# Biases folded into weight matrices, a cubic inverse root on VectorE and a new order of the work, in a two-layer transformer kernel

## Chip, cores and metric

One core of a Trainium2 chip runs the whole program. The metric is device time in microseconds (us) of one execution. A core has five engines with instruction queues of their own: PE (TensorE, matmuls), DVE (VectorE), ACT (ScalarE), POOL (GpSimd) and SP (which here only starts DMAs).

## What is computed

The input is 8192 tokens of 128 numbers (32 sequences of 256). Two layers follow each other; each is x + attention(xn) + mixture(xn), with xn the layer norm of x. Cut to what matters:

```python
# layer 0, attention: over the 16 heads of one token
q = xn @ Wq + bq
kv = (xn @ Wdown + bdown) @ Wup + bup
att = softmax(rope(q) . rope(k) / sqrt(8)) @ v
out = att @ Wout + bout
# layer 0, mixture: 8 experts, the best 2 of each token, and a shared expert
y = sum_e w[e] * ((silu(x @ w_gate[e]) * (x @ w_up[e])) @ w_down[e]) + shared
# layer 1, attention
h = ln(xn, ln_conv_g, ln_conv_b);  x = xn + causal_conv(h, 4 taps, 4 groups) + conv_b
h = ln(x, ln_attn_g, ln_attn_b);   q, k, v = h @ Wq + bq, h @ Wk + bk, h @ Wv + bv
x = x + (cumsum(cumsum(q)/n * k)/n) * v
x = x + gelu(ln(x) @ Wb + bb) @ Wu + bu
# layer 1, mixture: 14 experts with biases, the best 2 of each token, gelu
```

## The kernel before

Tokens lie on the 128 partitions, 128 to a tile, 4 tiles (512 tokens) to a chunk: 16 chunks. The layer norm runs over batches of up to four chunks: `norm` on DVE takes the statistics (L1450, L1453), then an inverse square root is found without a table, by a bit trick and three Newton steps. For some batches and for the attention of layer 1 in most pairs of chunks, `inverse_root` runs on DVE (L1415 to L1420, three instructions a step); for the others on POOL (L915 to L921). ACT or DVE then scales the rows.

Layer 0's attention works chunk by chunk: PE transposes xn (`x_feature`), `att_qkv` (L1127) multiplies by the joint matrix `wqkv`, and DVE does the products and sums over heads (`score` L1598, `sum` L1602, `weight` L1619, `out` L1628: four wide instructions of each kind per chunk), with the exponentials on ACT (L1317). The shared expert is `shared_gate` (L1157), `shared_up` (L1165), `shared_down_of` (L1146).

Layer 1's attention is a chain of 23 steps for a pair of chunks (`chain`, k from 0 to 22, u the chunk of the pair): k = 1 transposes, k = 2 is the convolution (L1188, L1194), k = 6 to 9 the joint product for q, k and v (L1204, L1206), k = 10 and 12 the running means, k = 3 and 13 norms on DVE, k = 16 to 21 the wide layer. Pairs 0, 1, 2, 3, 4 and 6 use one set of buffers, 5 and 7 another, which layer 0's attention uses before.

The mixtures are routed in five routes: chunks 0 to 7 and 8 to 15 of layer 0, and chunks 0 to 7, 8 to 12 and 13 to 15 of layer 1. For each route PE makes logits, DVE ranks them (`route`, `place`), POOL scatters the rows to DRAM in the order of the experts (L962), PE and ACT work through blocks of 256 rows (78 blocks in layer 0, 85 in layer 1: `x_block` L987, `gate_block` L1066, `up_block` L1075 in layer 0, `down_block` L1098), ACT sends results to DRAM, and POOL gathers them back (L975) for `mix` on DVE (L1645).

A bias is added by a matmul of its own: three bfloat16 rows that sum to the bias, on partitions 0, 32 and 64, against a matrix of ones. There is one behind each joint product of layer 0 (64, L1128) and of layer 1 (64, L1206), and one before each convolution (16, L1188) and each shared output (16, L1141). POOL splits the biases at the start (L887 to L892):

```python
nc.tensor.matmul(bank[:, 0:QKV], ones_h[0:PART_ROWS, :], bias(R_QKV0, QKV),
                 start=False, stop=True).then_inc(qkv_done, 1)
```

The order of each engine's work is not written out. `plan` lists some 540 stages for DVE, 1085 for PE and 1120 for ACT, with their needs, a cost and a place (`ATT_AT`, `CHAIN_AT`, `BLOCKS_AT`, ... ); `Plan.walk` runs through them as if each stage took its cost, and `orders` goes forward and backward three times and keeps the order that came out shortest. The engines then execute that order strictly, each its own queue; a stage that has to wait holds up all behind it on its engine.

## Time and profile before

| | |
|---|---|
| three runs, median (lowest to highest) | 1217.07 us (1215.84 to 1218.33) |
| the profiled execution, its own time | 1215.93 us |
| its span from first to last instruction | 1214.1 us |
| mean granted TensorE clock, as a share of full | 0.921 |
| busy share PE, DVE, ACT, POOL | 84%, 88%, 53%, 56% |

The span is covered by instructions of the five engines; the 1.8 us between span and time lie outside of what the trace shows. A row of a timeline gives start, duration, engine, line of the code, operation, output and input, their shapes, and in brackets how long the engine was idle before it and what ended that. PE's durations overlap (a matmul starts before the last one has drained), so its rate is read from start to start.

### The profile page before, as it was taken

How to read it: one execution, taken by the hardware profiler on the slowest of the kernel's cores; microseconds unless marked ns; L12 is line 12 of the kernel's file. 1: busy time of each engine (PE TensorE's matmuls, PEld its weight loads, DVE VectorE, ACT ScalarE, POOL GpSimd, SP SyncE). 2: the span in 40 equal slices, each digit the busy share in tenths (PEclk: the TensorE clock that was granted, in tenths of full speed). 3: DMA queues.
4: the chain of work that ended last, by engine and by line, in shares of the span. 5: the costliest groups of instructions: out<-in, count | busy, mean ns of one | idle time of the engine just before them, and what ended most of it. 6: DMA issues, size and time to landing. Idle time of an engine off the chain costs nothing.

```text
span 1214.1 us, 18813 instructions
## 1 busy us (share of the span) xinstructions
PE 1021.8 (84%) x5699; PEld 781.1 (64%) x5699; DVE 1073.0 (88%) x1992; ACT 648.7 (53%) x1510; POOL 676.1 (56%) x704
## 2 busy tenths in 40 slices
PE   4766158999989899988918698899989899999996
PEld 3545136888768777666706365776777678866862
DVE  5698999999999899999999999989998999745725
ACT  3344125455354655466504547676667676666753
POOL 4188888881078761043878778300287725777425
PEclk9966779999999999999957898999899899999998
DMA  9970126775567343121112114874664778656862
GB/s 333 309 185 33 42 89 206 205 210 173 161 175 229 113 135 110 44 87 42 40 45 84 41 46 126 268 222 121 181 211 123 221 229 233 193 152 179 256 199 74
DMA packets 179779, 185.79 MB, mean 153 GB/s; under 512 B 23231, under 2 KB 136895, under 8 KB 179551
## 3 DMA queue, kind: packets, MB, share of 16 engines
q1 hardware_dynamic: 118191, 127.62, 35.5%
q0 software_dynamic: 16384, 33.59, 9.4%
q10 hardware_dynamic: 45104, 23.37, 6.6%
q8 instruction: 47, 0.77, 0.3%
q14 instruction: 53, 0.43, 0.1%
HBM read 128.98 MB, written 59.19 MB: 155 GB/s over the span
## 4 chain that ended last, share of the span: by engine, by line
DVE 50%; PE 24%; issue 12%; POOL 10%; ACT 3%; DMA 1%; POOLq 0%; DVEq 0%; ACTq 0%
DVE att_work L1628 8%; DVE att_work L1602 6%; DVE att_work L1619 6%; DVE att_work L1598 6%; POOL rows L975 6%; PE M L1098 5%; PE M L1066 4%; DVE act_b L1573 3%; POOL xs L962 2%; DVE x_all L1645 2%; PE C L1028 2%; DVE ch_stats L1684 1%; DVE stats L1450 1%; PE C L987 1%; DVE att_work L1615 1%
## 5 line engine op out<-in xcount | busy, mean ns | idle before, releaser
L975 POOL DMA_INDIRECT rows<-ys,pos_u x256 | 284.7, 1112 | 213.3 <-DMA ys<-yb 106.1
L962 POOL DMA_INDIRECT xs<-xn_all,pos_u x256 | 320.3, 1251 | 104.3 <-issue 76.7
L1098 PE MATMUL M<-w_ring,act_b 128*128 128x128 f32 x1304 | 186.4, 287 | 0.9 <-ACT xbT L1284 0.9
L1066 PE MATMUL M<-xbT,w_ring 128*128 128x128 f32 (+1 forms) x992 | 177.7, 317 | 11.1 <-ACT xbT L1284 9.4
L1098 PEld LDWEIGHTS M<-w_ring,act_b 128*128 128x128 f32 x1304 | 165.6, 195 | 26.8 <-issue 15.6
L1066 PEld LDWEIGHTS M<-xbT,w_ring 128*128 128x128 f32 x992 | 143.2, 197 | 34.9 <-ACT xbT L1284 15.3
L1598 DVE TENSOR_TENSOR att_work<-att_work 128x2048 f32<-128x2048 f32 x64 | 144.8, 2286 | 0.0
L1619 DVE TENSOR_TENSOR att_work<-att_work 128x2048 f32<-128x2048 f32 x64 | 144.8, 2285 | 0.0
L1602 DVE TENSOR_REDUCE att_work<-att_work 128x256 f32<-128x2048 f32 x64 | 144.6, 2278 | 0.0
L1628 DVE TENSOR_REDUCE att_work<-att_work 128x128 f32<-128x2048 f32 x64 | 142.7, 2251 | 0.1
L1294 ACT ACTIVATE act_b<-M,w_ring 128x128 f32<-128x128 f32 x340 | 97.0, 368 | 51.3 <-PE M L1066 50.6
L1304 ACT COPY yb<-M 128x256 f32<-128x256 f32 x163 | 61.0, 374 | 114.2 <-PE M L1098 108.9
L1075 PE MATMUL M<-xbT,w_ring 128*128 128x256 f32 x312 | 83.8, 391 | 16.5 <-DVE act_b L1573 16.2
L1075 PEld LDWEIGHTS M<-xbT,w_ring 128*128 128x128 f32 x312 | 54.0, 192 | 29.4 <-DVE act_b L1573 23.7
L1289 ACT ACTIVATE act_b<-M 128x512 f32<-128x512 f32 x78 | 46.6, 597 | 42.8 <-PE M L1066 42.2
L1284 ACT COPY xbT<-M 128x256 f32<-128x256 f32 x163 | 61.8, 379 | 14.4 <-PE M L987 14.3
L1127 PE MATMUL A<-wqkv,att_work 128*128 128x384 f32 x128 | 57.6, 534 | 11.5 <-DVE att_work L1588 10.0
L987 PE MATMUL M<-sm,xb 128*128 128x128 f32 x326 | 63.7, 278 | 2.6 <-DMA xb<-xs 1.7
L987 PE MATMUL C<-sm,chain_work 128*128 128x128 f32 x192 | 32.9, 305 | 35.8 <-ACT chain_work L1349 23.2
L1573 DVE TENSOR_TENSOR act_b<-act_b,M 128x512 f32<-128x512 f32 x78 | 52.9, 678 | 6.5 <-PE M L1075 6.5
L902 POOL MEMSET starts<- 128x248 f32 (+3 forms) x4 | 1.4, 338 | 102.0 <-DVE pos_u L1544 102.0
L1331 ACT COPY att_work<-A 128x384 f32<-128x384 f32 x64 | 30.6, 480 | 48.2 <-PE A L1128 47.8
(282 smaller groups left out, 2003.0 us busy)
## 6 DMA issues: line engine op xcount, KB each, us to landing
w_ring<-packed SPq DMA_DIRECT2D x170, 289.0 KB
xb<-xs SPq DMA_DIRECT2D x163, 128.0 KB
ys<-yb ACTq DMA_DIRECT2D x163, 128.0 KB
w_ring<-wgu SPq DMA_DIRECT2D x78, 256.0 KB
xs<-rows SPq DMA_DIRECT2D x17, 640.0 KB, 8.6
w_ring<-wd SPq DMA_DIRECT2D x78, 128.0 KB
x_all<-x SPq DMA_DIRECT2D x8, 512.0 KB, 11.8
xs<-xn_all,pos_u POOLq DMA_INDIRECT x256, 2.3
```

Of the source, the lines that this page charges most:

```text
L962: pool.indirect_dma_start(xs[ROUTES[r][2]], bass.IndirectOffsetOnAxis(ap=pos_u[:, s, t:t + 1], axis=0), xn_all[:, t, :], None).then_inc(sc ...
L975: pool.indirect_dma_start(rows[:, n % ROWS_RING, t, s, :], None, ys[r], bass.IndirectOffsetOnAxis(ap=pos_u[:, s, at:at + 1], axis=0))\
L987: last = nc.tensor.transpose(bank[:, t * P:(t + 1) * P], tile, ident)
L1066: last = nc.tensor.matmul(M1[:, f * BT + s * n:f * BT + (s + 1) * n], weights(slot, layer, s)[:, f * P:(f + 1) * P], xbT[:, b % 2, s * n:( ...
L1075: last = nc.tensor.matmul(M2[:, f * BT:(f + 1) * BT], w_ring[:, slot, F + f * P:F + (f + 1) * P], xbT[:, b % 2, :], start=True, stop=True)
L1098: last = nc.tensor.matmul(bank[:, t * D:(t + 1) * D], act_b[:, b % 2, f, t * P:(t + 1) * P], down[:, f * D:(f + 1) * D], start=(layer == 0 ...
L1294: last = nc.scalar.activation(act_b[:, b % 2, f, s * P:(s + 1) * P], M1[:, f * BT + s * P:f * BT + (s + 1) * P], ACT.Gelu, bias=weights(b ...
L1573: v.tensor_tensor(now, now, M2[:, :].rearrange("p (f t) -> p f t", f=HALVES), ALU.mult)\
L1598: made[t % 2] = L.mark(v.tensor_tensor(prod[t % 2], q, k, ALU.mult))
L1602: summed[t % 2] = L.mark(v.reduce_sum(score[:, t, :, :], prod[t % 2], axis=AX.X))
L1619: made[t % 2] = L.mark(v.tensor_tensor(prod_v[t % 2], p, w, ALU.mult))
L1628: summed[t % 2] = L.mark(v.reduce_sum(att[:, t, :].rearrange("p (h d) -> p h d", d=DH), prod_v[t % 2], axis=AX.X))
```

## The change

Layer norm output has mean zero over its 128 features. So if 1 is added to each feature, x + 1 times a matrix is x times the matrix plus the sum of each column; the columns are shifted so that they sum to the bias. ACT adds the 1 while it copies the transposed rows out of PSUM (`x_feature`; k = 1 and 5 of `chain`, which lose their gain and shift there). The gains go into the matrices. `shape` on PE makes eight products against matrices filled with 1/128, `shape` on DVE subtracts or adds them in four instructions; `means` on DVE prepares two of the matrices in three. The bias matmuls of L1128, L1206 and L1188 are gone; the one of the shared output (L1141) stays, and POOL splits only its bias. `inverse_root` on DVE takes seven instructions after the guess's two, in place of nine.

The planner's costs are changed in places, attention's second halves have places of their own (`OUT_AT`), and 34 numbers (`SHAKES`) each shift the stages of a stretch a little and let the walk run again from there; the last order is used. The diff, cut (the remaining numbers of the places, `shaken`, which draws the shifts, and other costs left out):

```diff
+ROOT_PART = 0.375 ** 0.2
...
-ATT_AT = (241, -36, 1615, 742, 1311, 712, 478, 1140, 262, 338, 666, 1155, 1091, -445, 1725, 951)
+ATT_AT = (-439, 91, 485, 619, 790, 385, 789, 1018, 849, 1126, 860, 1088, 841, -835, 1485, 1656)
+OUT_AT = (-433, 90, 491, 669, 742, 410, 794, 1026, 852, 1132, 882, 1140, 847, -791, 1578, 1662)
+SHAKES = (350219, 5545083, 6202360, 10431106, 10922084, 13962980, 16489141, 20607021, 21177189, 25017904, 27187710,
...
+        for number in SHAKES:
+            begun = {key: x - self.stages[key][0] for key, x in ended.items()}
+            ended, found = forth(self.shaken(begun, latest(ended), max(ended.values()), number))
+        return found
...
+                    p.stage("DVE", "shape", ("means",), 0.8, ROUTE_AT[0] - 1, ("DVE", ("norm", 0, 0)))
+                    p.stage("DVE", "shape", ("shape",), 2.6, ROUTE_AT[0], ("PE", ("shape",)))
...
+            p.stage("PE", "prep", ("shape",), 4.8, at, (("ACT", ("prep",)), 5.0), ("DVE", ("means",)))
...
-                p.stage("PE", "att", ("qkv", ahead, t), 0.83, at + 2 + t, need, ("ACT", ("xT", ahead)),
+                p.stage("PE", "att", ("qkv", ahead, t), 0.5, at + 2 + t, need, ("DVE", ("shape",)), ("ACT", ("xT", ahead)),
                         ("DVE", ("hid", c, 1)))
...
-                L.link(g.tensor_copy(bias_parts[0:1, :], bias_row[0:1, :]))
-                L.link(g.tensor_tensor(bias_row[0:1, :], bias_row[0:1, :], bias_parts[0:1, :], ALU.subtract))
-                L.link(g.tensor_copy(mid_row[0:1, :], bias_row[0:1, :]))
+                nc.gpsimd.memset(less_row[0:1, :], -MEAN).then_inc(row_ready, 1)
+                rest = bias_row[0:1, R_BOUT:R_BOUT + D]
+                L.link(g.tensor_copy(bias_parts[0:1, :], rest))
+                L.link(g.tensor_tensor(rest, rest, bias_parts[0:1, :], ALU.subtract))
+                L.link(g.tensor_copy(mid_row[0:1, :], rest))
                 g.tensor_copy(bias_parts[32:33, :], mid_row[0:1, :])
-                L.link(g.tensor_tensor(bias_row[0:1, :], bias_row[0:1, :], mid_row[0:1, :], ALU.subtract))
-                g.tensor_copy(bias_parts[64:65, :], bias_row[0:1, :]).then_inc(bias_ready, 1)
+                L.link(g.tensor_tensor(rest, rest, mid_row[0:1, :], ALU.subtract))
+                g.tensor_copy(bias_parts[64:65, :], rest).then_inc(bias_ready, 1)
...
+            nc.gpsimd.memset(mean0, MEAN).then_inc(constants, 1)
...
+            def shape():
+                pe.wait_ge(prep_act, 1)
+                pe.wait_ge(row_ready, 1)
+                pe.wait_ge(means_ready, 1)
+                pe.wait_ge(w_shared, 32)
+                qkv1 = sm[:, S_WQ1:S_WQ1 + QKV]
+                nc.tensor.matmul(M0[:, 0:QKV], mean0, wqkv[:, :], start=True, stop=False)
+                nc.tensor.matmul(M0[:, 0:QKV], less_row[0:1, :], bias_row[0:1, R_QKV0:R_QKV0 + QKV],
+                                 start=False, stop=True)
+                nc.tensor.matmul(M1[:, :], mean0, shared_gu[:, :], start=True, stop=True)
+                nc.tensor.matmul(M2[:, 0:QKV], mean1, qkv1, start=True, stop=False)
+                nc.tensor.matmul(M2[:, 0:QKV], mean0[0:1, :], bias_row[0:1, R_QKV1:R_QKV1 + QKV],
+                                 start=False, stop=True)
+                conv, last = sm[:, S_CONV:S_CONV + TAPS * D], (TAPS - 1) * D
+                nc.tensor.matmul(AY[:, 0:last], mean_conv, conv[:, 0:last], start=True, stop=True)
+                nc.tensor.matmul(AY[:, last:], mean_conv, conv[:, last:], start=True, stop=False)
+                nc.tensor.matmul(AY[:, last:], mean0[0:1, :], bias_row[0:1, R_CONV:R_CONV + D], start=False, stop=True)\
+                    .then_inc(shape_done, 1)
...
-                    pe.wait_ge(bias_ready, 1)
+                    pe.wait_ge(shaped, 1)
...
-                nc.tensor.matmul(bank[:, 0:QKV], xT[:, t * P:(t + 1) * P], wqkv[:, :], start=True, stop=False)
-                nc.tensor.matmul(bank[:, 0:QKV], ones_h[0:PART_ROWS, :], bias(R_QKV0, QKV),
-                                 start=False, stop=True).then_inc(qkv_done, 1)
+                nc.tensor.matmul(bank[:, 0:QKV], xT[:, t * P:(t + 1) * P], wqkv[:, :], start=True, stop=True)\
+                    .then_inc(qkv_done, 1)
...
+                if c == 0:
+                    pe.wait_ge(bias_ready, 1)
                 nc.tensor.matmul(AY[:, :], ones_h[0:PART_ROWS, :],
-                                 bias(R_BOUT, D).unsqueeze(1).to_broadcast([PART_ROWS, TILES, D]),
+                                 bias_parts[:, :].unsqueeze(1).to_broadcast([PART_ROWS, TILES, D]),
...
-                    nc.tensor.matmul(bank[:, :], ones_h[0:PART_ROWS, :],
-                                     bias(R_CONV, D).unsqueeze(1).to_broadcast([PART_ROWS, TILES, D]),
-                                     start=True, stop=False)
...
-                                                    start=False, stop=(t == TILES - 1 and tap == TAPS - 1))
+                                                    start=(tap == 0), stop=(tap == TAPS - 1))
...
-                                     sm[:, S_WQ1:S_WQ1 + QKV], start=True, stop=False)
-                    nc.tensor.matmul(bank[:, 0:QKV], ones_h[0:PART_ROWS, :], bias(R_QKV1, QKV),
-                                     start=False, stop=True).then_inc(q1_done[lane][u], 1)
+                                     sm[:, S_WQ1:S_WQ1 + QKV], start=True, stop=True)\
+                        .then_inc(q1_done[lane][u], 1)
...
-                nc.scalar.copy(xT, A1[:, :]).then_inc(xT_copied, 1)
+                nc.scalar.activation(xT, A1[:, :], ACT.Copy, bias=1.0).then_inc(xT_copied, 1)
...
-                                                    ACT.Identity, scale=col(C_GCONV), bias=col(C_BCONV))
+                                                    ACT.Copy, bias=1.0)
...
+                    if k == 5:
+                        last = nc.scalar.activation(m.hT[u], bank[:, :], ACT.Copy, bias=1.0)
...
-                for _ in range(ROOT_STEPS):
-                    L.link(v.tensor_tensor(step, y, y, ALU.mult))
-                    L.link(v.scalar_tensor_tensor(step, step, -0.5, v_eps, ALU.mult, ALU.mult))
-                    L.link(v.scalar_tensor_tensor(y, step, 1.5, y, ALU.add, ALU.mult))
+                L.link(v.tensor_tensor(step, y, y, ALU.mult))
+                L.link(v.scalar_tensor_tensor(step, step, -0.5 * ROOT_PART, v_eps, ALU.mult, ALU.mult))
+                L.link(v.scalar_tensor_tensor(y, step, 1.5 * ROOT_PART, y, ALU.add, ALU.mult))
+                L.link(v.tensor_tensor(step, y, y, ALU.mult))
+                L.link(v.tensor_tensor(step, step, v_eps, ALU.mult))
+                L.link(v.scalar_tensor_tensor(step, step, -10 / 3 * ROOT_PART ** 2, step, ALU.add, ALU.mult))
+                L.link(v.scalar_tensor_tensor(y, step, 5.0 * ROOT_PART ** 4, y, ALU.add, ALU.mult))
...
+            def means():
+                dve.wait_ge(w_small, 48)
+                dve.wait_ge(constants, 2)
+                L.link(v.tensor_tensor(less_cols, cv[:, C_BCONV:C_BATTN + 1:2], cv[:, C_GCONV:C_GATTN + 1:2], ALU.subtract))
+                v.tensor_scalar(mean_conv, mean0, less_cols[:, 0:1], None, ALU.mult)
+                v.tensor_scalar(mean1, mean0, less_cols[:, 1:2], None, ALU.mult).then_inc(means_ready, 1)
+            def shape():
+                dve.wait_ge(shape_done, 1)
+                qkv1, conv = sm[:, S_WQ1:S_WQ1 + QKV], sm[:, S_CONV:S_CONV + TAPS * D]
+                v.tensor_tensor(wqkv[:, :], wqkv[:, :], M0[:, 0:QKV], ALU.subtract)
+                v.tensor_tensor(shared_gu[:, :], shared_gu[:, :], M1[:, :], ALU.subtract)
+                v.scalar_tensor_tensor(qkv1, qkv1, cv[:, C_GATTN:C_GATTN + 1], M2[:, 0:QKV], ALU.mult, ALU.add)
+                v.scalar_tensor_tensor(conv, conv, cv[:, C_GCONV:C_GCONV + 1], AY[:, :], ALU.mult, ALU.add)\
+                    .then_inc(shaped, 1)
```

Three places of the orders. `chain_work` and `rows` hold small vectors early in the program, M0, M1, M2, AY, A0, A1, C0 and C1 are PSUM banks.

First, PE behind the logits of the first route, before:

```order
L987 MATMUL C0<-sm,xn_all 128x128 x4
L1028 MATMUL C1<-sm,chain_work 128x8 x8
L1127 MATMUL A1<-wqkv,att_work 128x384
L1128 MATMUL A1<-bias_parts,ones_h 128x384
L1127 MATMUL A0<-wqkv,att_work 128x384
L1128 MATMUL A0<-bias_parts,ones_h 128x384
L1127 MATMUL A1<-wqkv,att_work 128x384
L1128 MATMUL A1<-bias_parts,ones_h 128x384
```

and now:

```order
L1062 MATMUL C0<-sm,xn_all 128x128 x4
L1123 MATMUL C1<-sm,chain_work 128x8 x8
L1086 MATMUL M0<-wqkv,rows 128x384
L1087 MATMUL M0<-chain_work,rows 128x384
L1089 MATMUL M1<-shared_gu,rows 128x512
L1090 MATMUL M2<-sm,rows 128x384
L1091 MATMUL M2<-chain_work,rows 128x384
L1094 MATMUL AY<-sm,rows 128x384
L1095 MATMUL AY<-sm,rows 128x128
L1096 MATMUL AY<-chain_work,rows 128x128
L1135 MATMUL C0<-chain_work,before_h 128x256
L1136 MATMUL C1<-chain_work,ones_h 128x256
L1224 MATMUL A1<-wqkv,att_work 128x384
```

The eight products of `shape` and the ranks of the first route (L1040 and L1041, now L1135 and L1136) stand ahead of the first joint products, which stood directly behind the logits before.

Second, DVE behind the first route's weights: statistics of the third batch (chunks 8 to 11), then the first scores, before:

```order
L1450 BN_STATS stats<-x_all 128x6 x8
L1406 MEMSET idle 128x1
L1450 BN_STATS stats<-x_all 128x6 x8
L1406 MEMSET idle 128x1
L1453 BN_AGGR mv_all<-stats 128x2 x16
L1588 TENSOR_TENSOR att_work<-att_work,A0 128x512
L1598 TENSOR_TENSOR att_work<-att_work 128x2048 x2
```

and now:

```order
L1568 BN_STATS stats<-x_all 128x6 x8
L1503 MEMSET idle 128x1
L1568 BN_STATS stats<-x_all 128x6 x8
L1503 MEMSET idle 128x1
L1571 BN_AGGR mv_all<-stats 128x2 x16
L1503 MEMSET idle 128x1
L1568 BN_STATS stats<-x_all 128x6 x8
L1503 MEMSET idle 128x1
L1568 BN_STATS stats<-x_all 128x6 x8
L1503 MEMSET idle 128x1
L1571 BN_AGGR mv_all<-stats 128x2 x16
L1706 TENSOR_TENSOR att_work<-att_work,A0 128x512
L1716 TENSOR_TENSOR att_work<-att_work 128x2048 x2
```

The fourth batch's statistics, which stood behind three of the first chunk's four score stages, follow directly upon the third's.

Third, PE around the first transposes of pair 0 (into C0 and C1), with the blocks of layer 0 (M0 to M2) around them, before:

```order
L987 MATMUL M0<-sm,xb 128x128 x2
L1075 MATMUL M2<-xbT,w_ring 128x256 x2
L1157 MATMUL A1<-att_work,shared_gu 128x512
L1098 MATMUL M0<-w_ring,act_b 128x128 x4
L1066 MATMUL M1<-xbT,w_ring 128x256 x2
L1165 MATMUL A0<-att_work,shared_gu 128x512
L987 MATMUL C0<-sm,chain_work 128x128 x4
L987 MATMUL C1<-sm,chain_work 128x128 x4
L987 MATMUL M0<-sm,xb 128x128 x2
L1075 MATMUL M2<-xbT,w_ring 128x256 x2
```

and now:

```order
L1263 MATMUL A0<-att_work,shared_gu 128x512
L1195 MATMUL M0<-w_ring,act_b 128x128 x4
L1163 MATMUL M1<-xbT,w_ring 128x256 x2
L1062 MATMUL M0<-sm,xb 128x128 x2
L1255 MATMUL A1<-att_work,shared_gu 128x512
L1172 MATMUL M2<-xbT,w_ring 128x256 x2
L1263 MATMUL A0<-att_work,shared_gu 128x512
L1062 MATMUL C0<-sm,chain_work 128x128 x4
L1062 MATMUL A1<-sm,xn_all 128x128 x4
L1195 MATMUL M0<-w_ring,act_b 128x128 x4
L1062 MATMUL C1<-sm,chain_work 128x128 x4
L1289 MATMUL C0<-sm,chain_work 128x128 x16
```

One more block's up product (L1075, now L1172) and the shared expert's second half (A1, A0) have come ahead of the transposes. On DVE, between the statistics of layer 1's first batch and the instruction that needs the next up product behind those transposes, there stand now four scores, four sums, two mixes, a weighting and a chain's norm, where there were three scores and three sums (with the smaller work between them some 42 us by the durations of the trace, in place of some 22).

## Rows read from the trace of the kernel before

**Rows 1.** The page: busy time of each engine, share of the span, instructions.

```profile
PE 1021.8 (84%) x5699; PEld 781.1 (64%) x5699; DVE 1073.0 (88%) x1992; ACT 648.7 (53%) x1510; POOL 676.1 (56%) x704
```

**Rows 2.** Busy time by stretch: PE, PEld, DVE, ACT, POOL, granted clock, DMA share, GB/s.

```profile
600.00:630.00 30.00, 10.49 (x61) 7.94 (x60) 29.28 (x43) 5.96 (x10) 23.90 (x21) 0.59 0.16 42
...
960.00:990.00 30.00, 30.00 (x193) 23.07 (x192) 29.83 (x22) 24.48 (x58) 15.24 (x13) 1.00 0.75 222
...
1050.00:1080.00 30.00, 29.53 (x175) 22.53 (x174) 8.09 (x37) 17.36 (x45) 22.98 (x24) 1.00 0.52 156
```

**Rows 3.** The chain that ended last, its last part: start us, us, what.

```profile
1169.61 1.10 PE M L1098 x8
...
1171.15 3.13 DMA ys<-yb
...
1204.17 3.65 DMA rows<-ys,pos_u
```

**Rows 4.** Timeline of DVE: start, us, instruction, [idle before <-releaser].

```profile
114.23 0.42 DVE L1495 TENSOR_REDUCE few<-chain_work 128x32 f32<-128x256 f32 x1 [3.38 <-ACT chain_work L1272]
...
387.05 0.29 DVE L1450 BATCH_NORM_STATS2 stats<-x_all 128x6 f32<-128x128 f32 x1
...
414.44 0.69 DVE L1573 TENSOR_TENSOR act_b<-act_b,M 128x512 f32<-128x512 f32 x1 [5.38 <-PE M L1075]
...
807.58 0.69 DVE L1615 TENSOR_REDUCE att_work<-att_work 128x32 f32<-128x512 f32 x1 [4.14 <-ACT att_work L1317]
...
927.79 0.69 DVE L1615 TENSOR_REDUCE att_work<-att_work 128x32 f32<-128x512 f32 x1 [3.01 <-ACT att_work L1317]
```

**Rows 5.** Timeline of DVE, two steps of the first inverse root.

```profile
16.24 0.18 DVE L1418 TENSOR_TENSOR newton<-rstd_all 128x16 f32<-128x16 f32 x1
...
16.86 0.17 DVE L1418 TENSOR_TENSOR newton<-rstd_all 128x16 f32<-128x16 f32 x1
```

**Rows 6.** Timeline of DVE, first routing.

```profile
42.63 0.42 DVE L1495 TENSOR_REDUCE few<-chain_work 128x32 f32<-128x256 f32 x1 [8.98 <-ACT chain_work L1272]
...
49.67 0.69 DVE L1588 TENSOR_TENSOR att_work<-att_work,A 128x512 f32<-128x512 f32 x1 [1.15 <-ACT att_work L1337]
51.07 0.42 DVE L1523 COPY chain_work<-C 128x256 f32<-128x256 f32 x1 [0.71 <-PE C L1041]
```

**Rows 7.** Timeline of PE, first products of the first attention.

```profile
42.04 1.63 PE L1127 MATMUL A<-wqkv,att_work 128*128 128x384 f32 x2
...
45.38 0.84 PE L1127 MATMUL A<-wqkv,att_work 128*128 128x384 f32 x2
```

**Rows 8.** The chain that ended last, 915 to 932 us.

```profile
915.93 0.65 PE A L1127 x2
916.57 0.17 PE A L1128
...
921.68 0.22 PE AY L1141
```

**Rows 9.** Timeline of PE, one block of the second mixture to the next.

```profile
1132.17 0.28 PE L1092 MATMUL M<-w_ring,ones_h 3*128 3x256 bf16 x1
...
1134.58 0.28 PE L1092 MATMUL M<-w_ring,ones_h 3*128 3x256 bf16 x1
```

**Rows 10.** Timeline of PE: first transposes of pair 0 and of the last batch.

```profile
410.08 0.63 PE L987 MATMUL C<-sm,chain_work 128*128 128x128 f32 x4 [3.43 <-ACT chain_work L1349]
...
1011.64 0.63 PE L987 MATMUL A<-sm,xn_all 128*128 128x128 f32 x4 [0.68 <-DVE xn_all L1476]
```

**Rows 11.** Timeline of DVE: last batch of statistics, end of a chain.

```profile
1004.53 0.29 DVE L1450 BATCH_NORM_STATS2 stats<-x_all 128x6 f32<-128x128 f32 x1 [0.16 <-DVE x_all L1582]
...
1016.02 0.68 DVE L1697 TENSOR_TENSOR chain_work<-chain_work,C 128x512 f32<-128x512 f32 x1
```

**Rows 12.** Timeline of POOL: first gather of chunks 8 on, first scatter of route 2.

```profile
573.09 2.73 POOL L975 DMA_INDIRECT rows<-ys,pos_u  x1 [12.68 <-DMA ys<-yb]
...
636.00 1.02 POOL L962 DMA_INDIRECT xs<-xn_all,pos_u  x1 [0.15 <-issue]
```

186 lines of the change are left out of this document (119 added, 67 removed).

## The prediction

> **What bounds the kernel now.** I read the page's busy shares first [rows 1]: DVE 88%, PE 84%, the others far less. Neither alone explains the span, so the view by stretches comes next [rows 2]. It shows two regimes. Up to about 1004 us DVE is busy nearly without a break (29.83 of 30 us in the stretch from 960), while PE may stand idle, as in the stretch from 600 (10.5 us of 30). From there on DVE has little to do (8.09 of 30 us from 1050) and PE is busy throughout. The border is the statistics of the last batch, at 1004.53 [rows 11], whose logits PE begins at 1011.64 [rows 10]. The chain that ended last says what closes the program [rows 3]: the last block's product ends at 1170.71, its result takes 3.13 us to DRAM, then POOL starts 24 gathers one behind the other, the last lands at 1207.8, and one mix and its store are left. So the time is: DVE's in-order work and its waits up to 1004; PE's work from there to the last block; some 43 us of ending that the change does not touch. I make the sum in these parts. Outside the start and the tail, DVE's waits of over 1 us are four: 3.38, 5.38, 4.14 and 3.01 us, 15.9 in all [rows 4].
>
> **Part by part.**
>
> *Inverse roots on DVE.* Two steps of the same instruction stand 0.62 us apart [rows 5], three instructions a step, 0.207 us each; two fewer save 0.41 us a call. Up to the last batch's logits there are 13 calls: five norms, two second roots, three pairs of the chain with two each. The one of the second batch lies beside PE's logits of the first route, which DVE is waiting for anyway (8.98 us idle [rows 6]). Twelve are on the path: **-5.0 us**. The seven behind it lie in the tail, partly beside PE; I count them as nothing, and as -2.9 at best.
>
> *Shaping the matrices.* The eight products have 2688 columns in all, seven times the 384 of a joint product. Such a product takes 0.65 us from start to start at full rate [rows 8], twice that where the first ones stand now: 1.63 us at 42.04, but 0.84 at 45.38 [rows 7], one level of the clock and then the other. So 4.6 to 9.1 us from 42.04; with the change of level where it is now, 3.3 us go at half rate and the end is near 48.2. That is hidden by the first routing on DVE, which runs from 42.63 to 48.52 (49.67 less the 1.15 idle [rows 6]). If the slow level lasted throughout, the end would be at 51.2 and DVE would stand 2.7 us. DVE's four instructions: the nearest row is 0.69 us for 512 elements out of PSUM [rows 6], two have 512 and two 384, some 2.5 us. They fill waits that are there now: 0.71 us for the ranks and 1.15 for the shared expert [rows 6]. The hidden product that stood in between runs later, 0.69. Together +1.3 if PE is in time, +4.0 if not, and nothing below that, since the two waits they fill are already set against them. I take **+1.3**, the nearer to the rows. The three instructions of `means` and POOL's shorter splitting lie in the 8.98 us. If that cover were gone, `means` would cost 0.8.
>
> The Trainium skill, "TensorE: Matmul & The Clock Gate", part 1, says that the throttled state is the default and that activity releases the throttle. By that rule the shaping products, which keep PE as busy as the joint products they displace, bring the full level at the same time, and the term stays at +1.3; were it otherwise, it would be the +4.0.
>
> *Bias matmuls.* One of 384 columns costs PE 0.17 us in a packed stretch, one of 512 0.22 [rows 8]. 128 and 16 of them go: 25 us of PE, most of it before 1004, where DVE decides and PE has room. There it is worth only what it takes from DVE's waits, below. In the tail lie 24 of the one and 6 of the other: -5.4.
>
> *The new order, up to the last batch.* The end of one chain and the next one's clearing have moved ahead of the last statistics: two instructions of 0.68 [rows 11], **+1.4**. As to the four waits: the first, for the second route's logits, should go, since its statistics are taken about 17 us earlier (second place of the orders). The second arises because PE stands at the transposes of pair 0 (3.43 us idle [rows 10]) with an up product behind them that DVE needs: from the statistics at 387.05 [rows 4] to that transpose it is 23 us, and DVE had 22 us of other work; now it has 42 (third place). The last two are waits for an exponential that ACT reaches late because PE's blocks and bias matmuls hold it up. Ahead of the last batch PE now has 64 + 40 + 10 bias matmuls (19.9 us) less, and three blocks, which stand behind it now. So all four can go: **-15.9**. An order that is new has waits of its own. The old one had these four, so the ends for new ones are 0 and 15.9; I take **+3.0**, the smallest of those known, since PE, the one waited for in three of the four, has become freer.
>
> *The tail.* A block of layer 1 takes PE 2.41 us [rows 9]. Three more, +7.2, less 5.4 of biases: **+2.0**, rounded up. ACT's copies are shorter or the same and lie beside PE; I cost them at nothing, and PE covers them.
>
> Sum: -5.0 + 1.3 + 1.4 - 15.9 + 3.0 + 2.0 = -13.2 us, or 1202.7 against the profiled execution's 1215.93. The median of the runs lies 1.1 above that one, so **1204** against 1217.07. With the ends of the unknowns: -19.1 (no new waits, roots in the tail counted) to +2.4 (new waits as long as the old and PE slow at the start), 1198 to 1219.
>
> **Rivals.** (A measurement of this kernel can tell some 0.2%, 2.4 us, from no change.)
>
> *The waits only move.* A new order's waits add up to what the old one's did: -0.3 us, 1217, no change. For it: the old order came from the same kind of walk. Against it: each of the four has its reason, and it is gone.
>
> *Route 2 starts late: slower.* Three gather stages, six transfers, now stand ahead of the first scatter of layer 1's first route on POOL, which is busy without a pause there; its 40 gathers take from 573.09 to 636.00 [rows 12], 1.57 us each, so 9.4 us. If DVE's ranks are ready before POOL is, the blocks of that route come 9.4 us late, and PE stands before them with pair 3's running means behind. It decides where the gathers do not begin earlier by as much. Alone, on top of my sum, it would give 1213; with waits that only move, 9.4 - 0.3, **1226**. Against it: blocks of layer 0 end earlier by the first two waits, 8.8 us, and now all of the pair's joint products stand ahead of PE's wait.
>
> *The tail shrinks too.* From 1011.64 to 1170.71 are 159 us, and PE's work there, each kind at its packed pitch like that of [rows 9], is some 152: 7 us are gaps. With these gone and no new waits before: -13.2 - 7 - 3 = -23, 1194.
>
> *The clock.* The granted clock was 0.59 where PE had 10 us of work in 30, and 1.00 where it had 30 [rows 2]. With fewer matmuls a stretch that now holds 1.00 could fall to 0.80: 25 us of work becomes 31, and with two such stretches nearly the whole gain, 12.5 us, is gone: 1216.5. Against it: nearly all that goes, goes out of dense stretches. The page named above would have the level follow activity, which speaks for it.
>
> **How the numbers follow.** Forecast 0.62, alone 1196 to 1213; waits only move 0.10; late start 0.08; shorter tail 0.13; clock 0.05; 0.02 for a slower one that I don't see. The range 1193 to 1219 leaves out the late start and the ends of the others, under 2 in 10. Faster by over 0.2%: forecast, shorter tail, and the lower halves of two cases at the border, 0.62 + 0.13 + 0.05 = 0.80. Within 0.2%: their middles, 0.09. Slower: the rest, 0.11.
>
> **What would show it.** In the new profile DVE's last batch of statistics should start at 992 to 995 instead of 1004.53; `place` of the first route within 2 us of 51.07; no wait of DVE over 2 us at the second route's maxima, at pair 0's first up product and at the weightings of chunks 12 and 14. From the last batch's logits to the end of the last block it should be 158 to 163 us, and 43 from there to the end. Seven root instructions of about 0.17 us a call, PE at most 1000 us busy. I am wrong if DVE shows a new wait of over 5 us before 1000, if the first scatter of route 2 comes later than 636, or if the last block ends later than 1165.

## The result and the profile after

| | before | after |
|---|---|---|
| median of four runs each (lowest to highest), us | 1217.7 (1215.84 to 1219.36) | 1209.4 (1205.32 to 1211.29) |
| ratio after to before, 95% interval | | 0.9936 (0.9916 to 0.9956) |
| the profiled execution, its own time and span, us | 1215.93, 1214.1 | 1205.32, 1203.5 |
| mean granted clock | 0.921 | 0.907 |

The change is faster by 8.3 us by the medians and by 0.64%, 7.8 us, by the ratio; 13 were forecast. The profiled execution of after is the fastest of its four, so its trace shows 10.6 us where the medians show 8.3. Single executions lie some 3 us to either side of their median, in larger sets more (35 of before: 1212.56 to 1223.79), and every trace below is a single execution.

The page of after, busy shares, beside [rows 1]: PE lost 128 + 16 bias matmuls and gained the shaping, 10.7 us less in all.

```profile
PE 1011.1 (84%) x5571; PEld 771.9 (64%) x5571; DVE 1064.8 (88%) x1959; ACT 651.2 (54%) x1518; POOL 666.4 (55%) x706
```

Timeline of DVE of after: start, us, instruction, [idle before <-releaser]. L1514 and L1520 are the first and the last of the seven instructions of one inverse root, L1613 at 41.23 is the start of the first routing, L1540 the first of the four shaping instructions, L1641 the first of `place`, L1763 a mix, L1568 the last batch's statistics.

```profile
16.72 0.17 DVE L1514 TENSOR_TENSOR newton<-rstd_all 128x16 f32<-128x16 f32 x1
...
17.98 0.17 DVE L1520 SCALAR_TENSOR_TENSOR rstd_all<-newton,rstd_all 128x16 f32<-128x16 f32 x1
...
41.23 0.42 DVE L1613 TENSOR_REDUCE few<-chain_work 128x32 f32<-128x256 f32 x1 [11.35 <-ACT chain_work L1366]
...
49.58 0.56 DVE L1540 TENSOR_TENSOR wqkv<-wqkv,M 128x384 f32<-128x384 f32 x1 [2.46 <-PE AY L1096]
...
51.83 0.42 DVE L1641 COPY chain_work<-C 128x256 f32<-128x256 f32 x1
...
346.23 2.31 DVE L1763 SCALAR_TENSOR_TENSOR x_all<-rows,w_pair,x_all 128x128 f32<-128x128 f32 x8 [2.04 <-DMA rows<-ys,pos_u]
...
384.28 2.32 DVE L1763 SCALAR_TENSOR_TENSOR x_all<-rows,w_pair,x_all 128x128 f32<-128x128 f32 x8 [3.23 <-DMA rows<-ys,pos_u]
...
848.71 0.45 DVE L1613 TENSOR_REDUCE few<-chain_work 128x20 f32<-128x280 f32 x1 [1.35 <-ACT chain_work L1366]
...
896.15 0.69 DVE L1700 TENSOR_TENSOR x_all<-x_all,AY 128x512 f32<-128x512 f32 x1 [1.33 <-PE AY L1230]
...
995.80 2.42 DVE L1568 BATCH_NORM_STATS2 stats<-x_all 128x6 f32<-128x128 f32 x12
```

The four waits of [rows 4] are gone. Behind 52 us four others of over 1 us have come, 7.95 us together; the two largest are mixes that stand ahead of the rows they need. The last statistics [rows 11] start at 995.80 instead of 1004.53.

Timeline of PE of after: the shaping (L1086 to L1096), the last batch's logits and the last block's product.

```profile
40.64 1.63 PE L1086 MATMUL M<-wqkv,rows 128*128 128x384 f32 x2
42.20 1.64 PE L1087 MATMUL M<-chain_work,rows 1*128 1x384 f32 x2
...
47.99 0.91 PE L1094 MATMUL AY<-sm,rows 128*128 128x384 f32 x2
...
49.06 0.48 PE L1096 MATMUL AY<-chain_work,rows 1*128 1x128 f32 x2
...
1002.51 0.63 PE L1062 MATMUL A<-sm,xn_all 128*128 128x128 f32 x4
...
1158.88 1.16 PE L1195 MATMUL M<-w_ring,act_b 128*128 128x128 f32 x8
```

The products run at the low level (384 columns in 1.63 us) up to about 47 and at the high one (0.91) from 47.99; the last ends at 49.54 and DVE stands 2.46 us for it. The 384 columns of a single row, L1087, took as long (1.64 us) as the full product L1086.

Timeline of POOL of after, beside [rows 12]: first gather of chunks 8 on, first scatter of route 2, first gather of the last route.

```profile
568.85 1.02 POOL L1050 DMA_INDIRECT rows<-ys,pos_u  x1 [6.15 <-DMA ys<-yb]
...
635.92 1.02 POOL L1037 DMA_INDIRECT xs<-xn_all,pos_u  x1 [0.15 <-issue]
...
1165.25 0.94 POOL L1050 DMA_INDIRECT rows<-ys,pos_u  x1 [33.61 <-DMA ys<-yb]
```

The first gather of the last route in the trace of before:

```profile
1174.91 1.26 POOL L975 DMA_INDIRECT rows<-ys,pos_u  x1 [32.15 <-DMA ys<-yb]
```

The gathers of layer 0 begin 4.2 us earlier than before, and three more stages of them end at the same time as the old ones: the scatter comes at 635.92 against 636.00. The 46 gathers take 67.1 us up to the scatter, the 40 of before took 62.9, so the six more cost 4.2 us and not 9.4.

The chain that ended last in after, its last part: start us, us, what.

```profile
1158.95 1.10 PE M L1195 x8
...
1186.06 7.07 PE A L1319 x16
...
1197.24 1.14 DVE xn_all L1763 x4
```

The last block ends at 1160.05, 43.45 us before the end, as before (43.39). But the chain is another: that of before went through the 24 gathers [rows 3], this one goes through the last pair's wide layer (L1319), which now runs on PE until 1193, and DVE's last mix, which waited 1.72 us for gathered rows before, finds them there. The ending kept its length, not its path.

Four marks cut every trace of this study alike: the first `place` on DVE, the last statistics of layer 1 on DVE, the first gather of the last route on POOL, the end of the span. For the kernels whose parts matter:

| stretch, us | before | after | order alone | work alone, second run | roots back | biases back |
|---|---|---|---|---|---|---|
| start to first `place` | 51.07 | 51.83 | 49.20 | 54.30 | 52.33 | 53.80 |
| to the last statistics (DVE) | 953.46 | 943.97 | 950.34 | 952.12 | 945.57 | 948.01 |
| to the last route's first gather (PE) | 170.38 | 169.45 | 174.82 | 164.23 | 171.45 | 173.75 |
| to the end | 39.19 | 38.25 | 39.24 | 38.45 | 38.85 | 39.14 |

So of the 10.6 us of the traces 9.5 come from DVE's long stretch, 0.9 each from the two behind it, and the start costs 0.8.

### The profile page after: what moved, and what is told of

It reads as the page before. It is cut to its first block, busy times and chain, and to the rows that moved or that the text cites. A ratio compares the mean times of both kernels' runs of the same rounds, so it can differ in the third digit from the quotient of the medians.

```text
span 1203.5 us, 18537 instructions
## 1 busy us (share of the span) xinstructions
PE 1011.1 (84%) x5571; PEld 771.9 (64%) x5571; DVE 1064.8 (88%) x1959; ACT 651.2 (54%) x1518; POOL 666.4 (55%) x706
## 4 chain that ended last, share of the span: by engine, by line
DVE 41%; PE 19%; issue 6%; ACT 2%; ACTq 0%; DVEq 0%
DVE att_work L1746 6%; DVE att_work L1720 5%; DVE att_work L1716 5%; DVE att_work L1737 5%; PE M L1195 3%; PE M L1163 3%; DVE x_all L1763 2%; DVE ch_stats L1802 1%; PE A L1314 1%; PE A L1289 1%; PE A L1319 1%; DVE stats L1568 1%; DVE act_b L1691 1%; DVE att_work L1725 1%; DVE xn_all L1763 1%
## 5 line engine op out<-in xcount | busy, mean ns | idle before, releaser
L1037 POOL DMA_INDIRECT xs<-xn_all,pos_u x256 | 328.3, 1283 | 111.0 <-issue 76.7
L1163 PE MATMUL M<-xbT,w_ring 128*128 128x128 f32 (+1 forms) x992 | 174.4, 313 | 13.7 <-ACT xbT L1378 8.3
L1172 PE MATMUL M<-xbT,w_ring 128*128 128x256 f32 x312 | 84.2, 393 | 17.2 <-DVE act_b L1691 16.9
L1172 PEld LDWEIGHTS M<-xbT,w_ring 128*128 128x128 f32 x312 | 54.5, 192 | 31.1 <-DVE act_b L1691 23.4
L1263 PE MATMUL A<-att_work,shared_gu 128*128 128x512 f32 x64 | 38.0, 679 | 38.8 <-DVE att_work L1706 38.8
L1062 PEld LDWEIGHTS C<-sm,chain_work 128*128 128x128 f32 x192 | 25.8, 160 | 45.5 <-issue 27.1
```

Source lines behind the costliest of these rows:

```text
L1037: pool.indirect_dma_start(xs[ROUTES[r][2]], bass.IndirectOffsetOnAxis(ap=pos_u[:, s, t:t + 1], axis=0), xn_all[:, t, :], None).then_inc(sc ...
L1062: last = nc.tensor.transpose(bank[:, t * P:(t + 1) * P], tile, ident)
L1163: last = nc.tensor.matmul(M1[:, f * BT + s * n:f * BT + (s + 1) * n], weights(slot, layer, s)[:, f * P:(f + 1) * P], xbT[:, b % 2, s * n:( ...
L1172: last = nc.tensor.matmul(M2[:, f * BT:(f + 1) * BT], w_ring[:, slot, F + f * P:F + (f + 1) * P], xbT[:, b % 2, :], start=True, stop=True)
```

## Experiments

All ratios are to the kernel before, timed beside them on the same chip (medians 1216.7 to 1217.6 us), with 95% intervals. The change itself has 0.9936 (0.9916 to 0.9956). It was timed in its own set of four only, so a difference between it and a run below goes by the two ratios and is uncertain by some 3 us.

**1. The new order alone** (the change's planner, numbers and order, with the work of before):

```diff
+ORDER = {engine: [stage for stage in stages if stage[0] not in ("shape", "means")] for engine, stages in ORDER.items()}
```

> The new order with the work of before: bias matmuls, three Newton steps, no shaping. Sum by parts (as I read the two traces: waits of DVE about -8 us, roots -4.9, biases in the tail -5.4, three more blocks in the tail +7.2, ends moved ahead +1.4, start +0.8): without roots, biases and shaping this is about +1 us against before, between -2 and +4. If the order is what gains and the arithmetic only fits in beside it: -6 us or better. If relief of PE is what gains: slower than before by 4 us or more, since DVE then waits for PE at places that the new order does not cover.

Measured: 1216.54 us, 1.0002 (0.9985 to 1.002). Its DVE and POOL rows that the table rests on:

```profile
49.20 0.42 DVE L1592 COPY chain_work<-C 128x256 f32<-128x256 f32 x1 [0.70 <-PE C L1110]
...
999.54 2.42 DVE L1519 BATCH_NORM_STATS2 stats<-x_all 128x6 f32<-128x128 f32 x12
...
1174.36 0.94 POOL L1044 DMA_INDIRECT rows<-ys,pos_u  x1 [38.22 <-DMA ys<-yb]
```

The order by itself is worth nothing. It brings the last statistics 5.0 us forward and pays 4.4 of it back in the tail, where three more blocks now stand. Its waits on DVE of over 0.5 us add up to 11.9 us, where before has 17.8. None of the four of [rows 4] is left, with all bias matmuls there; six others of over 1 us, 8.6 us in all, have come.

**2. The work alone, in the order of before** (shaping spliced in; chunk 0's first hidden product behind the first route, as in the change):

```diff
+    pe.remove(("ranks", 0))
+    at = pe.index(("scores", 0, 7)) + 1
+    pe[at:at] = [("shape",), ("ranks", 0)]
+    dve.insert(dve.index(("prep",)), ("means",))
+    dve.remove(("hid", 0, 0))
+    dve.insert(dve.index(("place", 0)), ("shape",))
+    dve.insert(dve.index(("weigh", 0)) + 1, ("hid", 0, 0))
```

> The order of before with the work of the change: shaping put in as in the change, no bias matmuls there, two-step roots on DVE. Sum by parts: roots -4.9, start +1 to +4, biases in the tail -5.4, and of the four waits of DVE (15.9 us) at least those two which hang on PE's room shrink: -8 to -14 us against before. If the order is what gains: -3 us at best. If relief of PE is what gains: the four waits go too, -16 us or better.

Measured: 1214.75 us, 0.9981 (0.9963 to 0.9999): a miss. DVE's timeline names one reason, a wait at the weights of the first route. ACT reaches their exponentials only behind chunk 0's copies, and those now wait for the shaping.

```profile
65.08 0.42 DVE L1676 TENSOR_REDUCE few<-chain_work 128x32 f32<-128x256 f32 x1 [5.19 <-ACT few L1374]
```

**3. The same, with that stage moved ahead on ACT**, where the change has it:

```diff
+    act.remove(("exps", 0))
+    act.insert(act.index(("qkv", 0, 0)), ("exps", 0))
```

> As the run of the change's work in the order of before, with one more stage moved: ACT's exponentials of the first route stand ahead of chunk 0's copies, as in the change, since DVE waited 5.19 us for them there. If order and arithmetic simply add up: that wait goes, -7 us against before, as much as the change itself. If the old order has no place for what the arithmetic frees: the wait returns further on and it stays at -1 to -4 us, and the change needs both.

Measured: 1211.58 us, 0.9953 (0.9937 to 0.9969), 5.7 us, between the two cases. DVE and POOL:

```profile
54.30 0.42 DVE L1644 COPY chain_work<-C 128x256 f32<-128x256 f32 x1
...
1006.42 2.42 DVE L1571 BATCH_NORM_STATS2 stats<-x_all 128x6 f32<-128x128 f32 x12
...
1170.65 0.94 POOL L1053 DMA_INDIRECT rows<-ys,pos_u  x1 [27.30 <-DMA ys<-yb]
```

With that stage moved, most of what the whole change gains comes with the work, hardly anything with the order alone; by the intervals 0 and 5.7 may add up to the 7.8 that the change's ratio gives, or leave a little for both together. The stretches say where: the work shortens the tail by 6.2 us (164.23 against 170.38) and, in the old order, DVE's stretch by 1.3 only, since its waits there stay (3.04, 5.46, 3.48 and 1.56 us in the places of [rows 4]). The new order shortens DVE's stretch by 3.1; both together, by 9.5.

**4. Roots back:** the change with the three Newton steps on DVE.

```diff
-                L.link(v.scalar_tensor_tensor(step, step, -0.5 * ROOT_PART, v_eps, ALU.mult, ALU.mult))
...
+                for _ in range(ROOT_STEPS):
+                    L.link(v.tensor_tensor(step, y, y, ALU.mult))
+                    L.link(v.scalar_tensor_tensor(step, step, -0.5, v_eps, ALU.mult, ALU.mult))
+                    L.link(v.scalar_tensor_tensor(y, step, 1.5, y, ALU.add, ALU.mult))
```

> The change with the three Newton steps back on DVE, in the same order. If roots lie on the path up to the last statistics: twelve calls of 0.41 us, +4 to +6 us against the change, so about -3 us against before, and the last statistics on DVE at 1000 to 1001 instead of 995.80. If DVE's waits take it up: within 1 us of the change.

Measured: 1212.26 us, 0.9963 (0.9948 to 0.9977), 3.3 us above the change, between the two cases; the last statistics came earlier than said. DVE and POOL:

```profile
383.52 2.32 DVE L1760 SCALAR_TENSOR_TENSOR x_all<-rows,w_pair,x_all 128x128 f32<-128x128 f32 x8 [1.66 <-DMA rows<-ys,pos_u]
...
997.90 2.42 DVE L1565 BATCH_NORM_STATS2 stats<-x_all 128x6 f32<-128x128 f32 x12
...
1169.35 0.94 POOL L1050 DMA_INDIRECT rows<-ys,pos_u  x1 [34.63 <-DMA ys<-yb]
```

From `place` to the last statistics DVE is busy 3.4 us longer (923.51 against 920.15), yet the stretch is only 1.6 longer: the wait of 3.23 us for gathered rows has shrunk to 1.66, and DVE's idle time there in all from 10.7 to 8.1. Part of what the shorter root saves ahead of that mix, DVE spends waiting for it. The two intervals overlap a little, so the 3.3 us are uncertain by nearly as much.

**5. Biases back:** the change with a matmul of zeros in the place of each that it took out.

```diff
-                nc.tensor.matmul(bank[:, 0:QKV], xT[:, t * P:(t + 1) * P], wqkv[:, :], start=True, stop=True)\
-                    .then_inc(qkv_done, 1)
+                nc.tensor.matmul(bank[:, 0:QKV], xT[:, t * P:(t + 1) * P], wqkv[:, :], start=True, stop=False)
+                nc.tensor.matmul(bank[:, 0:QKV], ones_h[0:PART_ROWS, :], no_bias[:, 0:QKV],
+                                 start=False, stop=True).then_inc(qkv_done, 1)
```

> The change with a matmul of zeros wherever it took a bias matmul out (64 + 64 of 384 columns, 16 of 512), in the same order: PE has the bias work of before, nothing else differs. If PE decides in the tail and has room before: +4 to +7 us against the change, all of it behind the last batch's logits, and the last statistics on DVE still within 2 us of 995.80. If the relief of PE also takes waits from DVE: the last statistics come 4 us or more later, and the whole is +8 to +15 us. If PE has room everywhere: within 1.5 us of the change.

Measured: 1215.95 us, 0.9987 (0.9974 to 1.0), 6.2 us above the change. DVE and POOL:

```profile
53.80 0.42 DVE L1646 COPY chain_work<-C 128x256 f32<-128x256 f32 x1
...
1001.81 0.29 DVE L1573 BATCH_NORM_STATS2 stats<-x_all 128x6 f32<-128x128 f32 x1 [0.16 <-DVE x_all L1705]
...
1175.56 0.94 POOL L1052 DMA_INDIRECT rows<-ys,pos_u  x1 [37.99 <-DMA ys<-yb]
```

The tail is 4.3 us longer (173.75 against 169.45). The other pair that differs there by these matmuls, and by the roots besides, order alone and the change, shows 5.4 (174.82 against 169.45). Seven other traces with the change's own work behind the last statistics (experiments 6 to 12) have tails from 169.3 to 171.2 us, so each of the two figures is uncertain by some 2 us. DVE's stretch is 4.0 longer, so the relief of PE seems to reach DVE too; the later start, 2.0, has no bias matmul in it. Neither case fits whole: the last statistics came as late as the one said, and the whole lost no more than the other.

**6. Two mixes later, and four signals.** Each shaping matrix signals by itself, and the two mixes that wait, with a norm, stand some stages later on DVE.

```diff
-                                 start=False, stop=True)
+                                 start=False, stop=True).then_inc(shape_done, 1)
...
+                dve.wait_ge(shape_done, 2)
...
+    for stage, behind in ((("mix", 0, 0), ("hid", 6, 1)), (("norm", 1, 0), ("score", 6, 0)),
+                          (("mix", 0, 3), ("score", 6, 0))):
+        order.remove(stage)
+        order.insert(order.index(behind) + 1, stage)
```

> The change with a signal behind each of the four matrices of the shaping, so that DVE takes the first as soon as it is there, and with two mixes that wait for gathered rows (2.04 and 3.23 us in the change) put 2.7 us later on DVE. If these waits lie on the path: the first route's place starts 1.6 us earlier than it would behind the last shaping product, the two waits go, and the whole is -5 to -7 us against the change, about -13 us against before. If DVE only waits elsewhere for it: the waits come back behind, within 2 us of the change.

Measured: 1207.57 us, 0.9919 (0.9904 to 0.9934), about 2 us under the change, which its uncertainty covers. The waits came back. First DVE's, then PE's timeline, 10 us later:

```profile
386.96 0.69 DVE L1704 TENSOR_TENSOR act_b<-act_b,M 128x512 f32<-128x512 f32 x1 [5.40 <-PE M L1182]
```

```profile
397.22 2.07 PE L1182 MATMUL M<-xbT,w_ring 128*128 128x256 f32 x4 [4.71 <-DVE act_b L1704]
```

DVE now waits 5.40 us for an up product, and PE behind it 4.71 for DVE's product of the next blocks, which stands behind mix and statistics. In this stretch PE's blocks and DVE's mixes hang on each other, and this exchange of neighbours only moved the wait. The signals without the exchange gave 0.9903 (experiments 10 to 12), so nothing shows a gain from the exchange.

**7. PE kept busy at the start, first try.** Seven matmuls whose result nobody reads, on a matrix of 1/128:

```diff
+            def warm(n):
+                for _ in range(n):
+                    nc.tensor.matmul(A0[:, :], mean0, mean0.unsqueeze(1).to_broadcast([P, TILES, P]), start=True, stop=True)
...
+                warm(5)
                 pe.wait_ge(w_first, 16)
...
                 last.then_inc(prep_pe, 1)
+                warm(2)
```

> The change with seven matmuls of no use on PE: five before the weights are there, two before the first logits, so that PE is busy from about 3 us on instead of 12. If activity is what raises the granted clock: the first route's logits, 8 chunks at 1.71 + 1.09 us a chunk at the low level from 25 to 40 us, and the shaping run at the high level in part, the change of level comes 8 us or more earlier than at 47, and the whole is -5 to -8 us against the change. If the level does not follow activity there: same pitch of 1.71 us up to 40, within 1.5 us of the change, or up to 1 us slower where the useless matmuls delay the first logits.

Measured: 1209.14 us, 0.9936 (0.992 to 0.9951), the change's own ratio. PE:

```profile
11.90 0.67 PE L1074 MATMUL M<-chain_work 32*128 32x256 f32 x2 [1.70 <-DMA sm<-small]
...
20.60 1.09 PE L1062 MATMUL C<-sm,xn_all 128*128 128x128 f32 x4 [4.41 <-issue]
...
23.53 1.72 PE L1130 MATMUL C<-sm,chain_work 128*128 128x8 f32 x8
```

The preparation ran at the high level, 0.67 us (1.19 in the change); then PE paused 4.41 us, and the logits ran at the low one.

**8. Experiments 6 and 7 together.**

> Both of the last two together on the change. If each gain is on the path they add up: -10 to -15 us against the change, 1195 to 1200 us. If the tail (PE, then the gathers) is fixed by something else than DVE's end of layer 0: the last statistics come earlier by that, and the end by less than half.

Measured: 1208.76 us, 0.993 (0.9914 to 0.9946): nothing adds up. The pause is there too (2.68 us), and so are DVE's waits for PE (5.40 and 1.89 us near 387 and 404).

**9. Seven instead of two behind the preparation:** `warm(7)`.

> As the run with useless matmuls on PE, but seven instead of two ahead of the first logits, so that PE has no pause of 4.41 us there; in that run the weights' preparation ran at the high level (0.67 us where the change took 1.19) and the logits behind the pause at the low one. If that pause let the level fall: logits of a chunk at 0.96 + 0.63 us from the start, DVE's 11.35 us wait for them shrinks to about 5, the first route's place comes 5 to 10 us earlier than 51.83, and the whole is -2 to -7 us against the change. If the level falls for another reason: the logits at 1.71 + 1.09 us as before and place at 52 to 55; the whole within 2 us of the change.

Measured: 1208.63 us, 0.9928 (0.9907 to 0.9949). PE:

```profile
22.26 0.63 PE L1062 MATMUL C<-sm,xn_all 128*128 128x128 f32 x4 [0.99 <-ACT chain_work L1366]
...
24.28 0.63 PE L1062 MATMUL C<-sm,xn_all 128*128 128x128 f32 x4 [0.60 <-ACT chain_work L1366]
24.75 1.66 PE L1130 MATMUL C<-sm,chain_work 128*128 128x8 f32 x8
26.78 1.09 PE L1062 MATMUL C<-sm,xn_all 128*128 128x128 f32 x4 [0.38 <-ACT chain_work L1366]
```

The logits begin at the high level, PE pauses 0.99 and 0.60 us for ACT, and at 24.75 the level is the low one; `place` came at 53.83, as in the second case.

**10 to 12. Those pauses filled, and the signals, apart and together.** One more such matmul stands ahead of the logits of chunks 1 to 3:

```diff
+                if layer == 0 and 1 <= c <= 3:
+                    warm(1)
```

With the four signals of experiment 6 (and the mixes where the change has them):

> The same with a useless matmul of 512 columns ahead of the logits of chunks 1 to 3 as well, where PE waits for ACT's rows, and with a signal behind each of the four matrices of the shaping. If the level then holds from 12 us on: the shaping's eight products take 4.6 us instead of 8.9, place starts at 42 to 45, and the whole is -4 to -8 us against the change, as far as the mixes' wait for gathered rows near 350 lets it through. If the gathered rows near 350 and 384 decide, as marks in the other runs suggest (a start 2.97 us later was 0.26 us at 800), place comes early and the whole stays within 2.5 us of the change. If the level falls anyway: place at 50 to 52, no difference.

The signals alone:

> The change with a signal behind each of the four matrices of the shaping, and nothing else. The run with useless matmuls and these signals was 10 us under the change by its median. If the signals are what gains (DVE no longer waits 2.46 to 4.35 us for the last product): place at 49.5 to 51 us, -5 to -10 us against the change. If the busy PE is: -1 to -3 us against the change, the three DVE instructions of 1.6 us that move into the wait.

The useless matmuls alone:

> The change with the useless matmuls of that run (five, seven, and one ahead of the logits of chunks 1 to 3), and one signal behind all four matrices. If the busy PE is what gains: -7 us or more against the change, with logits at 0.96 us up to 32 as in that run. If the signals are: within 3 us of the change. If the two add up, each takes about half of the 10 us.

| | one signal | four signals |
|---|---|---|
| the change | 0.9936 (0.9916 to 0.9956) | 0.9903 (0.9888 to 0.9919) |
| with the useless matmuls | 0.9886 (0.987 to 0.9903) | 0.9844 (0.9824 to 0.9865) |

By these ratios the signals bring 4 us, the matmuls 6, and both 11, each uncertain by some 3: **1199.18 us, 18.4 under the kernel before and the fastest of all here**. PE of the run with the useless matmuls alone:

```profile
23.24 0.96 PE L1132 MATMUL C<-sm,chain_work 128*128 128x8 f32 x8
...
30.55 0.96 PE L1132 MATMUL C<-sm,chain_work 128*128 128x8 f32 x8
...
33.78 3.42 PE L1132 MATMUL C<-sm,chain_work 128*128 128x8 f32 x16
...
37.05 1.63 PE L1093 MATMUL M<-wqkv,rows 128*128 128x384 f32 x2
```

Most of the logits now take 0.96 us, and the shaping begins at 37.05 instead of 40.64. But the level falls at about 33 although PE has no pause there; what it ran then were transposes and the logits' products of 8 columns. DVE with the signals alone:

```profile
47.95 0.55 DVE L1540 TENSOR_TENSOR wqkv<-wqkv,M 128x384 f32<-128x384 f32 x1
...
52.37 0.75 DVE L1546 SCALAR_TENSOR_TENSOR sm<-sm,cv,AY 128x512 f32<-128x512 f32 x1 [2.11 <-PE AY L1096]
```

Three of DVE's four instructions are done before the last product, which in that execution ran wholly at the low level. The traces show less than the medians: those of the signals alone and of both are the second slowest and the slowest of their five runs, with last statistics at 995.80 and 992.55. In which stretch the medians' gain lies is therefore only partly shown. Nor do the starts explain it: with both, `place` came at 49.95, about where the third case had it, which had no gain; with the signals alone it came at 53.04, not at 49.5 to 51. Only the matmuls alone came as one of its cases, the third. And an early start does not reach the end unhindered: the run of experiment 7 was 2.97 us behind the change on DVE at 315 us and 0.26 behind at 802, since the waits for gathered rows near 385 gave way.

## Why the prediction was right, and where its terms were off

Sign and range held, and the mechanism in the main: 1204 was forecast, 1193 to 1219 the range, 1209.4 came, and most of the gain lies where it was said to lie, in DVE's waits before the last batch. The terms, one by one:

- **Inverse roots, -5.0.** Seven instructions of 0.17 us, as expected. Taken back in the new order, 3.3 us by the medians, uncertain by nearly as much; in the traces part of the rest went into the waits for gathered rows (experiment 4). Right in kind, by the medians too large by a third: here a saving on DVE ahead of a wait for something else was not kept whole. The seven calls in the tail, counted as nothing, are not settled: the tail with the roots back is 171.45, 2.0 longer, but traces with the change's own tail reach 171.2.
- **Shaping, +1.3, with +4.0 as its other end.** Measured by the first `place`: 51.83 against 49.20 in the same order without shaping, +2.6; in other executions of the same start, up to 53.80, +4.6. Against before it is only 0.8 later, but partly by luck: the routing ahead of it began 1.4 us earlier (41.23 against 42.63), which no term counted, and DVE then stood 2.46 us for the last product, nearly the 2.7 of the slow case. The step that failed is "with the change of level where it is now". The level rose at 45.4 in the trace of before, at about 47 in that of after, and at about 59 in that of biases back. It is not fixed to a place in the program. The hidden product was behind, as priced.
- **The rule weighed for that term.** PE kept busy from 2.7 us on did run the preparation at the high level, and behind its pauses it was at the low one (experiments 7 and 9). But in the change PE had no pause from 28 us on and stayed at the low level to 47, in biases back its eight shaping products ran one behind the other from 40.72 to 51.5 at the low level, and in experiments 10 and 12 it lost the high one near 33 without a pause. The Trainium skill ("TensorE: Matmul & The Clock Gate", part 1) has the throttled state as the default and activity as what releases it: the first rows agree with that, the others do not, and there the measurement decides. Up to 40 in the change and near 33 in the two experiments PE ran transposes and products of 8 columns; no run here tells whether other work would have raised or kept the level there. The term should have gone by its ends.
- **Bias matmuls, -5.4 in the tail.** 4.3 and 5.4 by two pairs of traces, uncertain by some 2. Right as far as they show. What lies before 1004 was to be "worth only what it takes from DVE's waits, below"; that is some 4 us on DVE's stretch with the biases back.
- **Three more blocks in the tail, +7.2.** 4.4 (order alone against before, 174.82 - 170.38). What took the other 2.8 is open: the rival "the tail shrinks too" counted on gaps of 7 us, but PE's idle time in that stretch is 2.9 us before and 4.2 with the order alone, so no whole pauses were filled. With the biases the tail came out at -0.9 instead of +2.0.
- **The four waits, -15.9.** All gone, as forecast. It is the order that took them: they are gone in experiment 1 too, with all bias matmuls in place, while the work alone in the old order kept 13.5 us of them (experiment 3). Of the last two, for which the reason given was PE's relief, the work alone took 2.1 of 7.2 us.
- **New waits, +3.0.** This is the term that was mis-sized: 7.95 us in waits of over 1 us behind the first route. I took the smallest of the known waits because PE, the one mostly waited for, had become freer; but the largest two new ones wait for gathered rows, which POOL issues 1.25 us apart behind PE's last blocks of the first route. The order alone has brought such waits too (8.6 us, experiment 1). The rival "the waits only move" was half right: half of the old waits' time was back.

The late start of route 2 did not come: the gathers began 4.2 us earlier, the six more cost 4.2 us instead of 9.4, and the scatter kept its place to 0.1 us. Both halves were needed; at the price of 1.57 us each it would have come 5 us late. Nor did the rival of the clock come in the dense stretch it was worked out for. Busy time of after from 960 to 990 us, columns as in [rows 2], with the granted clock still at 1.00:

```profile
960.00:990.00 30.00, 29.78 (x184) 22.11 (x183) 29.83 (x22) 22.39 (x55) 22.34 (x17) 1.00 0.80 230
```

Of the signs that were to show each step, `place` (0.8 us later), the four places without waits, the seven instructions, the 43 us of ending (by another path) and the scatter were as said. The last statistics at 995.80 miss their 992 to 995, the logits to the last block at 157.5 us miss 158 to 163 on the good side, and PE is 1011 us busy, not under 1000: that sign left out the shaping which the prediction itself priced at 4.6 to 9.1 us, and with it 1021.8 less 25 gives 1001 to 1006; the rest is open. The mean clocks, 0.907 and 0.921, explain nothing here: the two executions of after with 0.905 and 0.907 are faster than the two with 0.918, and the last section says what the column leaves out.

## What to carry to other kernels

When an order is searched anew, count the old waits that go, and then price new ones by what the moved work needs and who delivers it, not by the engine that has just become freer: here half of the time came back, in other places. Take the parts of such a change apart by freezing the order and swapping the work, and the other way round; here the order alone was worth 0 and the work alone 5.7 of 8 us (2.3 until one stage on ACT was moved with it), which neither trace tells. Where an engine waits for the last of several results, give each a signal of its own before doing anything harder: here it was 4 us, uncertain by 3, for three more signals and three waits.

## What was not expected of the hardware

The moment at which TensorE's clock rises at the start differs from one execution to the next. In after, in roots back and in biases back PE executes the same instructions up to the first `place`, without a pause from 28 us to the ranks; the shaping's products change from the low to the high rate at about 47 in the first and at about 48 in the second, and in the third all of them ran at the low one. Pauses of 0.99 and 0.60 us were followed by the low level within 3 us (experiment 9), and in two runs it came without any pause (experiments 10 and 12). And the column of the granted clock is no witness at the very start: by windows of before it is 1.00 up to 50 us, where the same product takes 1.63 and then 0.84 us [rows 7]; the durations are to be believed. In after it is 0.50 from 30 to 40 us, where the products are as slow as in biases back, which has 1.00 there; there the logits of one chunk had run at the high level near 24. So mean clocks of whole executions can't be compared either.

POOL's splitting of the biases, which the change shortens from 1024 columns to 128, held up DVE. In the trace of before three instructions of the second inverse root, 16 columns each, took 0.90, 2.15 and 0.90 us and ended just behind the POOL instruction that ran beside them; in after the same root has none above 0.31:

```profile
24.17 2.12 POOL L891 TENSOR_TENSOR chain_work<-chain_work 1x1024 f32<-1x1024 f32 x1
```

```profile
24.18 2.15 DVE L1418 TENSOR_TENSOR newton<-rstd_all 128x16 f32<-128x16 f32 x1
```

```profile
23.28 0.31 DVE L1514 TENSOR_TENSOR newton<-rstd_all 128x16 f32<-128x16 f32 x1
```

Order alone, with the old splitting, shows the same three (0.90, 2.15, 0.90); no trace with the short one does. The root takes DVE 2.1 us instead of 6.2 (2.5 with the three steps back), and the 0.49 us that PE waited for DVE's rows at 30.49 is gone, a part of the routing's earlier start.
